# Output projection joined to the selective scan's block, in the scan's order, and the softmax shift taken from the norm's weights

## What was changed

1. `project_stage` becomes a coroutine in the same block as gates and scan. Its weights (but for the query and key weights) are loaded in step 22 of the 24, the rows of the first four pairs too, the residual of two spans in step 23. Its first two pairs are put ahead of the scan's last sum on TensorE, and their additions ahead of the last gate product on VectorE. Pairs and residual tiles are taken in the order of spans 2, 1, 0; the order of the transposes follows.
2. The shift uses 2 x max(kn_w^2), a bound on any normalised key's squared length, in place of the longest key found. The second squares, their sum and the maximum over keys go; the shift is computed behind the query block, in the loop.
3. At the scan's start, half of the third set of diagonals (12 of 24) and the skip's four diagonals move from ScalarE to POOL, and drives 3, 4 and 5 are put between the last tile's transposes.

```diff
-Ahead = namedtuple("Ahead", "... build decay make_skip drive")
+Ahead = namedtuple("Ahead", "... build decay make_blocks drive drive_between")
...
@@ gates_stage, TensorE: turn(i)
                     last.then_inc(turn_mm, 1)
+                    if i == TILES - 1:
+                        ahead.drive_between(pe, part)
@@ gates_stage, ScalarE, i == TILES
                     ahead.decay(act)
                     ahead.build(act, 4)
-                    ahead.build(act, 5)
-                    ahead.make_skip(act)
@@ gates_stage, POOL
+            pool.wait_ge(u_out, 16 * DIRECTIONS * DT)
+            pool.wait_ge(bturn_done, 2)
+            pool.wait_ge(du_done, TILES - 1)
+            ahead.make_blocks(pool)
...
@@ scan_stage
+        def make_blocks(pool):
+            m = FIRST_BUILDS[-1]
+            for k in range(BLOCKS - POOL_BUILDS, BLOCKS):
+                pool.tensor_tensor(diag[diag_slot(0, m)][:, k, :, :],
+                                   ident[:, :].rearrange("p (o l) -> p o l", o=1).broadcast_to([P, QUAD, P]),
+                                   tokens_b(0)[:, k, QUAD * m:QUAD * (m + 1)].rearrange("p (s o) -> p s o", o=1)
+                                   .broadcast_to([P, QUAD, P]), ALU.mult).then_inc(pool_built, 1)
+            pool.wait_ge(consts_in, 32)
+            for tile in range(DT):
+                pool.tensor_tensor(skip[tile], ident[:, :], dcol[:, tile:tile + 1].broadcast_to([P, P]),
+                                   ALU.mult).then_inc(pool_built, 1)
+        def turns_between(pe, part):
+            if part % 2:
+                make_drive(pe, DRIVES + part // 2)
...
@@ scan_stage, transfers
+                    if q == len(STEPS) - 2 and o == 4:
+                        sp.wait_ge(driven, last_drive(len(ROWS_OF) - 2, TURNED - 1))
+                        behind.load_weights(sp)
+                    if q == len(STEPS) - 2 and 11 <= o < 15:
+                        behind.load_y(sp, o - 11)
+                    if q == len(STEPS) - 1 and o < 2:
+                        sp.wait_ge(driven, ITEMS * q)
+                        behind.load_tokens(sp, o)
+            for i in (4, 5):
+                behind.load_y(sp, i)
             store(len(STEPS) - 1)
-            sp.wait_ge(y_out, 16 * len(STEPS))
@@ scan_stage, TensorE
-            for n in range(DRIVES, LAST + LAG):
+            for n in range(DRIVES + 3, LAST + LAG):
...
+                if n == LAST + LAG - 1:
+                    behind.project(pe, 0)
+                    behind.project(pe, 1)
                 if n >= LAG and (n - LAG) % QUAD == QUAD - 1:
                     sum_quad((n - LAG) // QUAD)
@@ scan_stage, VectorE
+            behind.add(dve, 0)
+            behind.add(dve, 1)
             multiply_gate(len(STEPS) - 1)
...
@@ project_stage
-        Y_SLOTS = 3
+        Y_SLOTS = 4
+        PAIR_ORDER = [SPAN_PAIRS * s + j for s in reversed(range(SPANS)) for j in range(SPAN_PAIRS)]
...
+        def project(pe, i):
+            if i == 0:
+                pe.wait_ge(weights_in, 16 * (WEIGHTS - 1))
+            pe.wait_ge(y_in[i % Y_SLOTS], 16 * (i // Y_SLOTS + 1))
+            if i >= BANKS:
+                pe.wait_ge(t_done, i - BANKS + 1)
+            else:
+                pe.wait_ge(scan.scanned, SCANNED - 2 + i // 2)
+            for j in range(2):
+                for a in range(DT):
+                    last = nc.tensor.matmul(ps[:, 2 + i % BANKS, j * DIM:(j + 1) * DIM],
+                                            y[:, i % Y_SLOTS, a, j * P:(j + 1) * P],
+                                            w_out[:, a, :], start=(a == 0), stop=(a == DT - 1))
+            last.then_inc(out_mm, 1)
...
-        BACK = [(c, a) for c in range(NC) for a in range(CT)]
+        BACK = [(c, a) for c in (3, 4, 2, 0, 1) for a in range(CT)]
...
@@ project_stage, ScalarE
                     if n >= 2:
-                        act.wait_ge(summed_again, n - 1)
-                        act.wait_ge(longest_done, sum(at < n - 1 for at in KEYS_AT))
+                        act.wait_ge(scaled, HEAD_DIM * (n - 1))
+                        if n - 2 == QUERIES_AT:
+                            act.wait_ge(summed_again, 1)
...
-                    for j in range(HEAD_DIM):
-                        act.wait_ge(scaled, HEAD_DIM * n)
-                        act.activation(square[:, m % 2, j, :], planes[:, j, m, :], ACT.Square).then_inc(squared_again, 1)
+                    act.wait_ge(scaled, HEAD_DIM * n)
+                    if m == QUERIES_AT:
+                        for j in range(HEAD_DIM):
+                            act.activation(square[:, m % 2, j, :], planes[:, j, m, :], ACT.Square).then_inc(squared_again, 1)
...
+                if n == QUERIES_AT + 1:
+                    act.wait_ge(bound_done, 2)
+                    act.wait_ge(summed_again, 1)
+                    act.activation(shift[:, :], own_square[:, :], ACT.Sqrt,
+                                   scale=bound[:, HEAD_DIM:HEAD_DIM + 1]).then_inc(shift_done, 1)
+                    act.wait_ge(shift_done, SHIFTED)
+                    act.activation(shift_split[:, 0, :], shift[:, :], ACT.Copy).then_inc(shift_done, 1)
+                if n == QUERIES_AT + 2:
+                    act.wait_ge(shift_done, SHIFT_REST)
+                    act.activation(shift_split[:, 1, :], shift[:, :], ACT.Copy).then_inc(shift_done, 1)
...
@@ project_stage, VectorE
-                    if BLOCKS[m] is not None:
-                        dve.wait_ge(summed_again, n)
-                        dve.reduce_max(longest[:, BLOCKS[m]:BLOCKS[m] + 1], square[:, m % 2, 0, :],
-                                       mybir.AxisListType.X).then_inc(longest_done, 1)
...
```

More of the change, by code:

```diff
@@ L627, in sort_stage, with gates_stage @@
     nc.all_engine_barrier()
-Ahead = namedtuple("Ahead", "load load_rows clamp_rates exponential_rates negate_rates build decay make_skip drive")
+Ahead = namedtuple("Ahead", "load load_rows clamp_rates exponential_rates negate_rates build decay make_blocks drive drive_between")
 GatesDone = namedtuple("GatesDone", "du_done dt_mm turn_mm turn_done bturn_mm log_done delta_out turned_out bc_out")
-def gates_stage(nc, block, sems, w, xpad, u_dram, delta_dram, duT_dram, bc_dram, u_first, consts, ahead):
+def gates_stage(nc, block, sems, w, xpad, u_dram, delta_dram, duT_dram, bc_dram, u_first, consts):
     with ExitStack() as room:
@@ L701, in gates_stage @@
         LOADS_AT, BUILDS_FROM = DT + 1, DT
+        ahead = yield
         RING = []
@@ L1076, with scan_stage @@
 EXP_MAX = 82.0
-def scan_stage(nc, block, sems, w, xpad, u_first, consts, u_dram, delta_dram, duT_dram, bc_dram, sz_dram, ydir_dram,
-               gates):
+ScanDone = namedtuple("ScanDone", "driven scanned decayed summed weighted sums_read y_out skipped forwarded copied")
+Behind = namedtuple("Behind", "load_weights load_y load_tokens project add")
+def scan_stage(nc, block, sems, w, xpad, u_first, consts, u_dram, delta_dram, duT_dram, bc_dram, sz_dram, ydir_dram):
     with ExitStack() as room:
@@ L1166, in scan_stage @@
         FIRST_BUILDS = (1, 0, 2)
+        POOL_BUILDS = BLOCKS // 2
         def drive(n):
@@ L1256, in make_drive @@
                 pe.wait_ge(diag_act, diagonals_through(row, m))
+                if row == 0 and m == FIRST_BUILDS[-1]:
+                    pe.wait_ge(pool_built, POOL_BUILDS)
             if n >= DRIVES:
@@ L1345, in first_drives @@
                 make_drive(pe, n)
-        before = gates(Ahead(load_first, load_first_rows, clamp_rates, exponential_rates, negate_rates, build_first,
-                             first_decays, make_skip, first_drives))
+        def turns_between(pe, part):
+            if part % 2:
+                make_drive(pe, DRIVES + part // 2)
+        gates, project = yield
+        next(project)
+        behind = project.send(ScanDone(driven, scanned, decayed, summed, weighted, sums_read, y_out, skipped, forwarded,
+                                       copied))
+        before = gates.send(Ahead(load_first, load_first_rows, clamp_rates, exponential_rates, negate_rates, build_first,
+                             first_decays, make_blocks, first_drives, turns_between))
         @block.sync
@@ L1547, in _ @@
                     multiply_gate(q - 1)
+            behind.add(dve, 0)
+            behind.add(dve, 1)
             multiply_gate(len(STEPS) - 1)
+        next(project, None)
+        yield
 HEADS = 128
@@ L1583, with project_stage, place @@
 VALUE = HEAD_DIM + 1
-def project_stage(nc, w, y_dram, xtok_dram, vpadded, own, qrows_dram, kparts_dram):
-    with ExitStack() as ctx:
+def project_stage(nc, block, sems, w, y_dram, xtok_dram, vpadded, own, qrows_dram, kparts_dram):
+    with ExitStack() as room:
         def sb(name, shape, dt=FP32):
-            return ctx.enter_context(nc.sbuf_tensor("s4_" + name, shape, dt))
+            return room.enter_context(nc.sbuf_tensor("s4_" + name, shape, dt))
         def sem(name):
```

(140 more changed lines are left out.)

39 lines of the change are left out of this document (11 added, 28 removed).

## The computation

```python
# layer 0: a Mamba block with two directions over 2304 tokens of 256 channels
def mamba_branch(xz, ..., A_log, D):
    x, z = split(xz)                                  # 512 channels each
    x = silu(dwconv(x)); delta = softplus(x @ ... + dtproj_b); A = -exp(A_log)
    return selective_scan(x, delta, A, Bm, Cm, D) * silu(z)
out = yf + flip(yb)
out = einsum('bdl,od->bol', out, m_out_proj_w)        # the output projection
x = out.reshape(B, C, H, W) + x
# layer 1: attention (128 heads of 2) and mixture of 8 experts (top 2)
def _rmsnorm(x, w):
    return x * rsqrt(mean(x * x, axis=-1) + EPS) * w
t = tokens(x); n = _ln_t(t)                           # layer norm
q, k, v = split(n @ w_qkv.T)
q, k = _rmsnorm(heads(q), qn_w), _rmsnorm(heads(k), kn_w)
t = t + softmax(causal(q @ k.T / sqrt(2))) @ v @ w_proj.T
t = t + ffn(_ln_t(t))
```

## The kernel as it stood

| what | before |
|---|---|
| median of 3 runs | 2155.24 us (2153.68 to 2158.01) |
| the profiled execution's own time | 2162.19 us |
| span of the slowest core in it | 2160.1 us (cores 2142.2 to 2160.1) |
| mean granted TensorE clock by core | 0.918 to 0.932 |
| busy: PE, DVE, ACT, POOL | 85%, 82%, 74%, 32% |
| scan's first item starts | 481.73 us |
| block with the projection | 1187.3 to about 1307 us |

### Profiler output for the unedited kernel

How to read it: one execution, slowest core, us unless ns; L and a number is a source line. 1 busy time by engine, 2 the same in 40 slices (tenths; PEclk the granted TensorE clock), 3 DMA queues, 4 the chain that set the end, 5 groups by cost and what they waited for, 6 DMA issues and landing times. The chain is left out here.

```text
span 2158.9 us, 73983 instructions; the slowest of 8 cores (2142.2 to 2160.1 us)
## 1 busy us (share of the span) xinstructions
PE 1826.8 (85%) x33360; PEld 1385.0 (64%) x33360; DVE 1774.5 (82%) x1722; ACT 1602.5 (74%) x2224; POOL 695.5 (32%) x218
## 2 busy tenths in 40 slices
PE   6789966338999999999998764999999999969998
PEld 4589923237777777777775642545555555549998
DVE  6877889998999999999998585878888888856675
ACT  5875568798989898889864165989999999942222
POOL 0000010008999999999998031000000000000000
PEclk8788978559999999999999986999999999979999
DMA  4000035374444435465641423000100000012220
GB/s 121 1 15 30 30 114 189 118 193 111 120 120 106 127 99 140 114 156 135 156 127 40 164 82 112 27 25 28 29 28 28 29 28 29 21 48 85 94 97 16
DMA packets 113531, 179.99 MB, mean 83 GB/s; under 512 B 18232, under 2 KB 77384, under 8 KB 110848
## 3 DMA queue, kind: packets, MB, share of 16 engines
q1 hardware_dynamic: 113216, 175.27, 28.5%
HBM read 121.69 MB, written 52.66 MB: 81 GB/s over the span
## 5 line engine op out<-in xcount | busy, mean ns | idle before, releaser
L1518 POOL TENSOR_TENSOR s_hc<-s_h,s_crep 128x1536 f32<-128x1536 f32 x192 | 662.4, 3487 | 235.9 <-DVE s_h L1544 234.9
L2154 ACT ACTIVATE s_probs<-s_ps 128x1536 f32<-128x1536 f32 (+1 forms) x448 | 576.3, 1492 | 24.9 <-PE s_ps L2271 24.4
L2309 PE MATMUL s_ps<-s_probs,vaug 128*6 128x288 f32 (+8 forms) x7168 | 361.4, 323 | 4.7 <-DVE s_y L2225 4.7
L1544 DVE TENSOR_TENSOR_SCAN s_h<-s_decay,front_w_xp,s_ps 128x768 f32<-128x768 f32 x192 | 335.1, 1794 | 13.2 <-PE s_ps L1266 11.4
L1266 PE MATMUL s_ps<-s_diag,xpad 128*32 128x128 f32 x7680 | 228.6, 274 | 14.1 <-issue 14.0
L1266 PEld LDWEIGHTS s_ps<-s_diag,xpad 128*32 128x32 f32 x7680 | 217.5, 111 | 32.9 <-issue 31.4
L2263 PE MATMUL s_ps<-s_q,s_k 21*128 21x288 bf16 (+8 forms) x3584 | 196.6, 242 | 47.6 <-ACT s_probs L2154 37.8
L2309 PEld LDWEIGHTS s_ps<-s_probs,vaug 128*6 128x6 f32 (+1 forms) x7168 | 149.4, 87 | 119.7 <-issue 5.7
L2263 PEld LDWEIGHTS s_ps<-s_q,s_k 21*128 21x128 bf16 x3584 | 108.2, 93 | 158.5 <-ACT s_probs L2154 100.3
L2211 DVE SCALAR_TENSOR_TENSOR s_apart<-s_apart,s_power 128x1408 f32<-128x1408 f32 x128 | 207.4, 1620 | 2.2
L1266 PE MATMUL s_ps<-u_first,xpad 128*32 128x128 f32 x6144 | 181.7, 273 | 21.7 <-issue 21.3
(11 more groups left out here) (266 smaller groups left out, 3378.2 us busy)
## 6 DMA issues: line engine op xcount, KB each, us to landing
xpad<-delta SPq DMA_DIRECT2D x48, 384.0 KB, 4.5
s_delta<-delta SPq DMA_DIRECT2D x48, 384.0 KB, 4.7
expert_raw<-in_W_dram SPq DMA_DIRECT2D x16, 1024.0 KB, 7.6
s_k<-kparts SPq DMA_DIRECT2D x128, 81.0 KB
delta<-s_big SPq DMA_DIRECT2D x8, 1152.0 KB, 4.5
duT<-xpad SPq DMA_DIRECT2D x16, 576.0 KB, 3.8
xpad<-duT SPq DMA_DIRECT2D x24, 384.0 KB, 4.5
s_crep<-bc SPq DMA_DIRECT2D x96, 96.0 KB, 3.0
```

Source lines behind the costliest of these rows:

```text
L1518: pool.tensor_tensor(hc[:, slots, :], h[:, slots, :], crep[:, m:m + 1, :].broadcast_to([P, PAIR, SPAN]), ALU.mult).then_inc(weighted, 1)
L1544: dve.tensor_tensor_scan(h[:, n % RING, :], decay[n % DECAYS], drive(n), state, ALU.mult, ALU.add).then_inc(scanned, 1)
L2154: act.activation(probs[:, n % PROBS, 0:size, :], ps[:, at:at + size, :], ACT.Exp, scale=HEAD_DIM ** -0.5).then_inc(probs_done, 1)
L2309: last = nc.tensor.matmul(ps[32 * i:32 * i + rows, Y_BANK, at:at + cols], vpadded[:, first:v + VALUE], src, start=((u, j) in (EARLY[0], LA ...
```

## A guess before measuring

Where the change acts, chains between engines were taken to bound the kernel: 21 us (projection) - 0.7 (transposes) + 9.5 (key and query blocks), about 30 us off 2155.2, so 2125 us, range 2116 to 2136.

## Timing with the edit

Faster: a run takes 0.73% less time than it did.

| | before | after |
|---|---|---|
| median time | 2156.54 us (2155.24 in the first three runs; 2157.83 with a fifth at 2228.49) | 2140.56 us (2136.61 to 2143.20) |
| ratio, 95% interval | | 0.9927 (0.9910 to 0.9944) |
| second comparison, later | 2166.00 us | 2147.00 us, ratio 0.9912 (0.9887 to 0.9936) |
| span of the slowest core, profiled | 2160.1 us | 2137.8 us |
| mean span of the eight cores, profiled | 2150.3 us | 2126.6 us |

The kernel is faster, by 16 to 19 us where 30 were forecast; 2140.56 us lies above the range. Executions in which one die showed a lower clock and a longer time (such as the one of 2228.49 us) are left out of all ratios, medians and means from here on.

The account below looks back on a forecast made before the run.

Parts of the forecast that it names:

- The projection: End of scan: two of nine pairs fill TensorE's idle time, seven follow without a gap; 21 us gained.
- the early loads: Scan's last steps: no cost counted; named only as possibly holding up the scan's own loads in the one queue.
- the new order of the transposes: Behind the projection: more transposes are left behind the last normalised tile; 0.7 us lost.
- the warning against a slower kernel: Early loads hold up the scan's own and TensorE gets less clock in attention and experts; 2159 us, chance of slower 0.02.
- The start of the scan: Scan's start: earlier drives fill VectorE's 4.06 us gap, but ScalarE's next decay paces the items after it; zero gain.
- The blocks of queries and keys: Loop over key and query blocks and what follows its last scaling: together 9.5 us gained.
- The loop: Key and query blocks: 8.5 us between scalings, from 9.97; three periods give 4.5 us, the shift's operations take 1.5 back.
- The tail: From the last scaling to the issue of the shift's store: 12.8 us becomes about 6.3; 6.5 us gained.
- Less clock for TensorE in attention and experts: With its rest at the boundary gone, TensorE is granted less clock; 4% on 850 us would give 2159 us.

Follow-up runs that it names:

- second comparison: Changed kernel, unaltered, run again beside new runs of the kernel before on one chip: 2147.00 us beside 2166.00 us, ratio 0.9912.
- the second chip: Chip that ran the changed kernel again, unaltered (2147.00 us), and the changed kernel with the residual's early loads cut to 32 of 256 channels (2143.13 us).

## Afterwards

### Why the prediction was wrong

The kernel became 16 to 19 us faster, in the main because the projection now fills TensorE's idle time at the end of the scan and follows it without a gap (20.4 us). The forecast was 30 us. The step that failed is the early loads, whose cost had been put at nothing: 5.5 us.

**The projection: right.** The forecast was that two pairs of tiles fill TensorE's idle time before the scan's last sum and the other seven follow without a gap, 21 us gained, less 0.7 us for the new order of the transposes. From the last scan to the first scaling of the keys the eight cores need 56.8 us, 77.2 us before: 20.4 us, against 20.3. Both terms hold: the projection's end moved from 54.1 to 33.1 us after that scan, and from there to the first scaling 23.7 us pass, 23.1 before.

**The early loads: the step that failed, and the main cause found for the shortfall.** They were taken to cost nothing; only the warning against a slower kernel named them, and it saw them hold up the scan's loads in the one queue. What they hold up is TensorE's instructions, which come in packets through the same transfer engines. The scan's last two steps take 34.1 and 28.1 us in place of 30.2 and 26.5: 5.5 us lost. With all early loads moved behind the scan the two steps took 29.7 and 26.5 us; with the residual's loads alone moved, 33.7 and 26.5 us. With those loads left in place but cut to an eighth of their bytes, the second step took 26.5 us, so issuing them is not the cost. TensorE's stops between matmuls of more than 0.9 us in which it waited for no semaphore ("issue") add up, on the mean of the cores, to 2.1 us in the last step but one before the change, 5.8 us after it, and 1.4 us with the loads late; in the last step to 0, 1.7 and 0 us. On the cores looked at they lie 256, 257 or three times 256 instructions apart: the length of a packet. The granted clock of the last step but one fell too, from 1.00 to 0.97. A transfer for which nothing waits is still not free: TensorE's 66,720 instructions come through the same transfer engines. The early loads still paid: put behind the scan they gave back 6.0 us there and cost 7.9 us behind it, 1.9 us net.

**The start of the scan: counted as zero, lost 1.2 us.** The forecast was that drives made earlier on TensorE gain nothing there. That part was right: ScalarE's decays, not the drives, pace the items after the third, so the gap only moved (4.06 us before the fourth item, 3.42 us before the fifth). Unseen was that POOL's builds slow VectorE. Operations of 2304 elements with two inputs in SBUF take up to 3.28 us beside them and 2.56 us without, and the first scan comes 2.6 us later on every core. With that part alone put back, the stretch fell from 41.7 to 39.1 us, while the first step rose from 33.7 to 35.1 us. The Trainium skill's "SBUF — State Buffer" (SBUF: two separate sides) names a port pair that the two engines lock for a whole instruction, VectorE when it reads two inputs from SBUF; the traces agree: POOL's second build starts at 460.00 us, VectorE's two-input operation ends at 462.45, and the build ends 0.90 us after it, having taken 3.35 us.

**The blocks of queries and keys: the size was off.** The forecast was 9.5 us; measured are 8.4 us (66.2 to 57.8). The loop gave 3.2 us in its last three periods, against 3.0 (4.5 less 1.5), and 1.1 us more in the first, which the sum had left out. The tail was forecast to gain 6.5 us, 12.8 us becoming 6.3. To the last store 7.4 us pass, since POOL's two subtractions take 3.38 us (2.50 before) beside VectorE's split of the shift (which takes 1.83 us, and 0.76 us alone before). Then 4.6 us pass to the next block, where 2.9 us had passed behind the smaller store of the shift. Over both, the tail went from 15.7 to 12.0 us.

**Less clock for TensorE in attention and experts: not seen in the first pair of traces.** This was the forecast's strongest way to a slower kernel. From the attention's first exponential to the end the kernel took 839.0 us, 839.5 before, with a mean granted clock of 0.97 in both.

**What is left.** In the traces the stretches that the change touches are 22.0 us shorter; 30 less 5.5, 1.2 and 1.1 is 22. The times say 16 us (12 to 19) in the first comparison and 19 us (14 to 24) in the second. The spread from the mean core to the slowest does not explain the difference: it is about 12 us for both kernels. On the second chip the same stretches of the changed kernel are 19.9 us shorter than those of the only whole trace of the kernel before (taken in the first comparison), and the mean spans differ by 19.4 us, so traces and times agree there; the attention and the experts took 848 us in place of 839 with less clock granted, but only for the changed kernel and the one with its residual's loads cut were traces taken there. In the first comparison the traced execution of the kernel before took 2162.19 us, where four others took 2153.68 to 2158.01 us, and which stretches were shorter in those was not traced. These 6 us of the first comparison stay open.

### What to carry to other kernels

Loads moved ahead into a stage where TensorE works through many small instructions are not free, even if nothing waits for their data: count these instructions, look for "issue" gaps in the middle of a run of matmuls, and spread the bytes, or put them where TensorE waits anyway. The residual's 1.5 MB cost 1.6 us in the last step of the scan and nothing when issued behind the last item's loads, 7.8 us ahead of their first use. Work given to POOL beside a VectorE chain of two-input operations should be charged to that chain.

### What the runs showed of the hardware that was not expected

- TensorE's instructions arrive in packets of 16,384 bytes (261 packets for 66,720 instructions), over the same transfer engines as the data. With the engines full, two packets lay 9.2 us apart, and TensorE stood for 1.67 us; with those loads moved or cut it did not stand. Even before the change there were such stops, 2.1 us in the scan's last step but one.
- POOL and VectorE slow each other both ways: VectorE from 2.56 to 3.28 us, a small one-input operation on 128 elements from 0.23 to 0.95 us; POOL's multiplications of 128 elements took 0.40 us once and 2.71 us each in the three that followed.
- On one chip the changed kernel's TensorE was granted 0.87 to 0.95 from 1800 to 2110 us, where the first traces have 0.96 on every core, and attention and experts took 9 us longer.
